# New order of work at both ends of a two-layer cross-attention kernel

## The chip, the cores and the metric

The kernel runs on one core of one Trainium2 chip. The metric is the device time of one execution in microseconds (us). The engines are named as the profile names them: PE is TensorE's matmul side and PEld its weight load, DVE is VectorE, ACT is ScalarE, POOL is GpSimd, SP is SyncE, which issues all the DMAs here. Each engine works through its own list of instructions in order; semaphores join the lists.

## The reference, cut to what matters

Four batches of 1024 rows `x` with 512 features attend to 64 context rows each, twice. All of it is float32.

```python
# layer 0 : one head
attn  = softmax(x @ ctx.T);  ti = attn @ ctx
h     = tanh(concat([x, ti]) @ trans_W + trans_b) + x
# layer 1 : 16 heads of 32
Q, K, V = split_heads(h @ Wq.T + bq), split_heads(ctx @ Wk.T + bk), split_heads(ctx @ Wv.T + bv)
a     = softmax(Q @ K.T / sqrt(32)) @ V
y     = h + merge_heads(a) @ Wo.T + bo
out   = (y - mean(y)) * rsqrt(var(y) + 1e-5) * gamma + beta
```

## The kernel before, in words

The 4096 rows go in 8 blocks of 512, a block in 4 tiles of 128 rows. Matmuls take each operand as a high part and a low part (`HI`, `LO`) and add three products (`split_products`, L408): ACT makes the high part, DVE or POOL subtracts it from the full value for the low part. So each operand takes a pair of steps, `x_split`, `h_split`, `q_split`, `attended_hi` and `attended_lo`, `probs_T_hi` and `probs_T_lo`, one on ACT and one on DVE or POOL, and TensorE waits for the second.

Every engine's list is written by hand: a set-up that also does layer 0 and the queries of block 0, then `step` once for block 0 (`has_prev` is false there), in a loop for the next blocks and once more for the last but one, then `finish`, which holds the output part of block 6 and the attention and output part of block 7. A `step` does layer 0 and the queries of the next block, and the softmax, attention and output of its own.

Three places matter here.

Start of block 1. In the set-up ACT and DVE split the x of block 1 (`x_split(first, 1, ...)`, four chunks, whose DMAs SP issues at L319) between the first two and the last two of the queries of block 0 (`q_split(first, 0, c)`). TensorE goes from the queries (L503) to `layer0_scores(first, 1)` (L443), which needs all of x, and to `attn_scores(first, 0, 0)`, which needs all four query chunks. In the first `step` ACT's list goes `probs_exp` of tile 1 (L774), `tanh` of chunk 0 (L749), `h_split` of chunk 0 (L753), `probs_T_hi` of tile 0 (L780), `probs_exp` of tile 2, `tanh` of chunks 1 and 2. `h_split` waits for DVE's `h_add` (L988). `probs_T_hi(0)` also waits for `v_scr_out`, the stores of V to scratch memory.

Statistics in `finish`. `residual_stats(st, t)` adds a tile of block 6's output to its residual and takes mean and variance by `bn_stats` and `bn_aggr` (L1072 to L1076); `residual7_stats(t)` does so for block 7 (L1167 to L1171). Between them DVE makes the low parts that TensorE waits for: `probs7_T_lo` (L1155) ahead of `attend7`, `attended7_lo` (L982) ahead of `output7`.

The end. Tiles 1 to 3 of block 7 are finished by DVE. `centred7` (L1202) makes (r - mean) * gamma and `scaled_result7` (L1211) makes that * rstd + beta, each a `scalar_tensor_tensor` with two tensors from SBUF. For tiles 2 and 3 `rstd` comes from ACT's square root (`deviation`, L880) and four steps of DVE on one column each (`root7`, L1193 to L1199), for tile 1 from POOL (`roots`). Tile 3 comes in two halves of 256 features. POOL meanwhile does the multiply by gamma and the add of beta of block 6 (`affine`, L1342 and L1344) and of block 7's tile 0 (`affine7`, L1404 and L1406). SP stores block 6's tiles, then tiles 1, 2 and 0 of block 7, then the halves of tile 3.

Of the kernel before, what the change touches and what calls it, by code (L numbers as in the profile page):

```python
# [27 lines left out]
ALU = mybir.AluOpType  # L28
# [59 lines left out]
def build(nc, xT, ctxT, w1, w2, wqT, wkT, wvT, woT, cols, rows, out):  # L88
# [7 lines left out]
    with ExitStack() as stack:  # L96
# [3 lines left out]
        def sem(name):  # L100
            return stack.enter_context(nc.semaphore(name))
# [73 lines left out]
        def flat(ap, n):  # L175
# [42 lines left out]
        centred7_done, root6_step, root6b_step, root7_step = (sem(n) for n in ("centred7_done", "root6_step", "root6b_step", "root7_step"))  # L218
        ROOT_STEPS = 9
        last_stored = sem("last_stored")  # L220
        sum7_step, av7, att7_hi, att7_lo, stats7_step = (
            sem(n) for n in ("sum7_step", "av7", "att7_hi", "att7_lo", "stats7_step"))
        x_lo, h_lo, p_norm, y_step = (sem(n) for n in ("x_lo", "h_lo", "p_norm", "y_step"))
# [26 lines left out]
        def _(sp):  # L250
# [133 lines left out]
                load_rows(Step(BLOCKS - 1), 0, t, r7)  # L384
            for t in range(TILES):
                store(Step(BLOCKS - 1), -1, t)
            for n, t in ((1, 1), (2, 2), (0, 0)):
                if n:
                    sp.wait_ge(last_tile_done, n)
                else:  # L390
                    sp.wait_ge(y_step, Step(BLOCKS).at(-1, PART))
                sp.dma_start(out[Step(BLOCKS).rows(-1, t * P, P), :], r7[:, t, :]).then_inc(r_free[t], 16)
            for half in range(2):
                features = slice(half * HALF, (half + 1) * HALF)
                sp.wait_ge(last_tile_done, 3 + half)
                sp.dma_start(out[Step(BLOCKS).rows(-1, 3 * P, P), features], r7[:, 3, features]).then_inc(last_stored, 16)
            for t in range(TILES):
                sp.wait_ge(r_free[t], PER_BLOCK * (BLOCKS if t < TILES - 1 else BLOCKS - 1))
            sp.wait_ge(last_stored, 32)
# [323 lines left out]
        def _(act):  # L723
# [75 lines left out]
            def step(st):  # L799
                prev = st.has_prev  # L800
                probs_exp(st, 0, 1)
                tanh(st, 1, 0)
                h_split(st, 1, 0)
                probs_T_hi(st, 0)
                probs_exp(st, 0, 2)
                tanh(st, 1, 1)
                tanh(st, 1, 2)
                h_split(st, 1, 1)
                probs_T_hi(st, 1)
                h_split(st, 1, 2)  # L810
# [126 lines left out]
            context_hi(K_PARTS, v_out[:, HI, 0, :], out_ps[1])  # L937
            for c in (0, 1):
                q_split(first, 0, c)
            x_split(first, 1, range(CHUNKS))  # L940
            for c in (2, 3):
                q_split(first, 0, c)
            h_bias(first, 0, 0)
            h_bias(first, 0, 1)
            scores0(first, 1)
# [15 lines left out]
        def _(dve):  # L961
# [102 lines left out]
                dve.wait_ge(h_biased, st.at(d, PART * (c + 1)))  # L1064
                dve.transpose(h_turn[:, :, c, :], hf[:, c, :].rearrange("p (j n) -> p j n", n=SQUARE)).then_inc(h_turned, PART)

            def residual_stats(st, t):
                if t == 0 and st.has_prev:
                    dve.wait_ge(ln_done, st.at(-1, PER_BLOCK))
                dve.wait_ge(out_proj, st.at(0, PART * (t + 1)))  # L1070
                dve.wait_ge(h_rows_in[t], st.at(0, PER_BLOCK))
                dve.tensor_tensor(r[:, t, :], out_ps[t % 2], r[:, t, :], ALU.add).then_inc(r_sum, PART)  # L1072
                dve.wait_ge(r_sum, st.at(0, PART * (t + 1)))
                dve.bn_stats(stats[:, t, :], r[:, t, :]).then_inc(ln_stats, PART // 2)
                dve.wait_ge(ln_stats, st.at(0, PART * t + PART // 2))
                dve.bn_aggr(mv[:, t, :], stats[:, t, :]).then_inc(ln_stats, PART // 2)  # L1076

            def step(st):
                sums(st, 0, 1)
# [39 lines left out]
            def finish(st):  # L1119
# [41 lines left out]
                        dve.wait_ge(att7_hi, CHUNKS * half + c // 2 * 2 + 2)  # L1161
                        biased_lo(act_s[:, LO, c, cols], att7_ps[half][c], bias[:, 3, c:c + 1], act_s[:, HI, c, cols]).then_inc(att7_lo, 1)

                def residual7_stats(t):
                    dve.wait_ge(out_proj, st.at(1, PART * (t + 1)))
                    dve.wait_ge(h_rows_in[t], st.at(1, PER_BLOCK))
                    dve.tensor_tensor(r7[:, t, :], out7_ps[t], r7[:, t, :], ALU.add).then_inc(r_sum, PART)  # L1167
                    dve.wait_ge(r_sum, st.at(1, PART * (t + 1)))
                    dve.bn_stats(stats7[:, t, :], r7[:, t, :]).then_inc(stats7_step, 1)
                    dve.wait_ge(stats7_step, 2 * t + 1)  # L1170
                    dve.bn_aggr(mv7[:, t, :], stats7[:, t, :]).then_inc(stats7_step, 1)  # L1171

                def last_residual7_stats():
                    t = TILES - 1
# [11 lines left out]
                    dve.wait_ge(stats7_step, 2 * t + (2 if t < TILES - 1 else 3))  # L1186
                    dve.tensor_scalar(var7[:, t:t + 1], mv7[:, t, 1:2], EPS, None, ALU.add).then_inc(var_made, 1)

                def root7(t):

                    tile, done = slice(t, t + 1), 4 * (t - 2)
                    dve.wait_ge(std_done, t - 1)
                    dve.reciprocal(rstd7[:, tile], std[:, tile]).then_inc(last_root_step, 1)  # L1193
                    dve.wait_ge(last_root_step, done + 1)
                    dve.tensor_scalar(ysq7[:, tile], rstd7[:, tile], rstd7[:, tile], -0.5, ALU.mult, ALU.mult).then_inc(last_root_step, 1)
                    dve.wait_ge(last_root_step, done + 2)
                    dve.tensor_scalar(ysq7[:, tile], ysq7[:, tile], var7[:, tile], 1.5, ALU.mult, ALU.add).then_inc(last_root_step, 1)
                    dve.wait_ge(last_root_step, done + 3)
                    dve.tensor_scalar(rstd7[:, tile], ysq7[:, tile], rstd7[:, tile], None, ALU.mult).then_inc(last_root_step, 1)  # L1199

                def centred7(t):
                    dve.scalar_tensor_tensor(out=r7[:, t, :], in0=r7[:, t, :], scalar=mv7[:, t, 0:1], in1=bcast[:, 0, :],  # L1202
# [2 lines left out]
                def scaled_result7(t, cols):  # L1205
                    dve.wait_ge(centred7_done, t)
                    if t == 1:
                        dve.wait_ge(root7_step, ROOT_STEPS)
                    else:
                        dve.wait_ge(last_root_step, 4 * (t - 1))  # L1210
                    dve.scalar_tensor_tensor(out=r7[:, t, cols], in0=r7[:, t, cols], scalar=rstd7[:, t:t + 1], in1=bcast[:, 1, cols],  # L1211
                                             op0=ALU.mult, op1=ALU.add).then_inc(last_tile_done, 1)

# [13 lines left out]
                shift7(2)  # L1227
                probs7_T_lo(0)
                sums7(2)
                residual_stats(st, 2)  # L1230
                probs7_T_lo(1)
                max7(3)
                shift7(3)
# [1 line left out]
                sums7(3)  # L1235
                attended7_lo(0, (2, 3))
                probs7_T_lo(2)
                residual_stats(st, 3)
                probs7_T_lo(3)
                residual7_stats(0)  # L1240
                residual7_stats(1)
                attended7_lo(1, range(CHUNKS))
                dve.wait_ge(rows_in, 16)
                dve.wait_ge(stats7_step, 4)
                centred7(1)
                residual7_stats(2)
                variance7(2)
                scaled_result7(1, slice(0, D))
                centred7(2)
                root7(2)  # L1250
                scaled_result7(2, slice(0, D))
                last_residual7_stats()
                variance7(3)
                centred7(3)
                root7(3)
                scaled_result7(3, slice(0, HALF))
                scaled_result7(3, slice(HALF, D))

            first = Step(0)
            for c in range(CHUNKS):  # L1260
# [25 lines left out]
            context_lo(K_PARTS, v_out[:, :, 0, :], out_ps[1])  # L1286
            for c in (0, 1):
                q_split(first, 0, c)
            x_split(first, 1, range(CHUNKS))
            for c in (2, 3):  # L1290
                q_split(first, 0, c)
            turn(first, 0, 0)
            turn(first, 0, 1)
            shifted(first, 0, 0)
# [10 lines left out]
        def _(pool):  # L1305
# [70 lines left out]
            def finish(st):  # L1376
# [22 lines left out]
                    pool.wait_ge(step, 8)  # L1399
                    pool.tensor_tensor(shift[:, tiles], minus_mean[:, 0:n], rstd[:, tiles], ALU.mult).then_inc(step, 1)  # L1400

                def affine7(t):
                    pool.wait_ge(ln_done, st.at(1, PART * (t + 1)))
                    pool.tensor_tensor(r7[:, t, :], r7[:, t, :], bcast[:, 0, :], ALU.mult).then_inc(y_step, PART // 2)  # L1404
                    pool.wait_ge(y_step, st.at(1, PART * t + PART // 2))
                    pool.tensor_tensor(r7[:, t, :], r7[:, t, :], bcast[:, 1, :], ALU.add).then_inc(y_step, PART // 2)  # L1406

                norm7(0)
                norm7(1)
# [9 lines left out]
                roots(4, 6, root7_step)  # L1419
                affine(st, 0, 2)  # L1420
                affine(st, 0, 3)
                affine7(0)
# [58 lines left out]
```

## Time and profile before

| | us |
|---|---|
| median of 3 runs (lowest, highest) | 468.33 (467.91, 468.35) |
| the profiled execution's own time | 467.71 |
| its span, first to last instruction | 465.6 |
| PE busy | 449.4 (97%) |
| DVE busy | 364.7 (78%) |
| ACT busy | 240.1 (52%) |
| POOL busy | 232.9 (50%) |

The profile is of the one execution of 467.71 us; its span leaves 2.1 us around it. Times in rows count from the span's start. The mean granted TensorE clock was 0.993 of full speed. PE's share of the span is an average over a start, eight blocks and an end, so it does not say how much of either end is waiting; the timelines do.

### The profile page before, as it was taken

How to read it: one execution, taken by the hardware profiler on the slowest of the kernel's cores; microseconds unless marked ns; L12 is line 12 of the kernel's file. 1: busy time of each engine (PE TensorE's matmuls, PEld its weight loads, DVE VectorE, ACT ScalarE, POOL GpSimd, SP SyncE). 2: the span in 40 equal slices, each digit the busy share in tenths (PEclk: the TensorE clock that was granted, in tenths of full speed). 3: DMA queues.
4: the chain of work that ended last, by engine and by line, in shares of the span. 5: the costliest groups of instructions: out<-in, count | busy, mean ns of one | idle time of the engine just before them, and what ended most of it. 6: DMA issues, size and time to landing. Idle time of an engine off the chain costs nothing.

```text
span 465.6 us, 7329 instructions
## 1 busy us (share of the span) xinstructions
PE 449.4 (97%) x2340; PEld 375.6 (81%) x2340; DVE 364.7 (78%) x527; ACT 240.1 (52%) x385; POOL 232.9 (50%) x236
## 2 busy tenths in 40 slices
PE   8999998999999999999999999999999999999991
PEld 7888787788887888788887888878887888888780
DVE  5884797769885897769886798668886798788977
ACT  6664636832478126841468135851469225755541
POOL 2031066321568337681558428681458517653586
PEclk9999999999999999999999999999999999999997
DMA  7999047531042540526033350526024350047013
GB/s 268 349 297 231 10 109 163 181 73 20 2 123 81 132 96 12 178 67 152 0 79 124 107 118 0 158 90 158 1 49 156 98 106 2 23 144 197 1 45 136
DMA packets 58268, 50.44 MB, mean 108 GB/s; under 512 B 23680, under 2 KB 40832, under 8 KB 58240
## 3 DMA queue, kind: packets, MB, share of 16 engines
q1 hardware_dynamic: 58240, 50.09, 38.5%
q8 instruction: 14, 0.23, 0.2%
q14 instruction: 14, 0.11, 0.1%
HBM read 28.58 MB, written 20.97 MB: 106 GB/s over the span
## 4 chain that ended last, share of the span: by engine, by line
PE 76%; DVE 7%; SPq 5%; issue 3%; ACT 3%; DMA 3%; POOL 1%; DVEq 0%; ACTq 0%; POOLq 0%
PE acc L408 26%; PE out_ps L408 25%; PE sc_ps L408 13%; PE pT_ps L529 4%; PE pT_ps L443 2%; SPq L310 2%; DMA r<-w 2%; DMA xf<-xT 1%; PE acc L485 1%; PE acc L486 1%; SPq L314 1%; ACT pT_s L780 1%; DVE pT_s L1053 1%; SPq L282 1%; DVE xf L1202 1%
## 5 line engine op out<-in xcount | busy, mean ns | idle before, releaser
L1319 POOL TENSOR_TENSOR s<-s,rden 128x1024 f32<-128x1024 f32 x28 | 58.1, 2076 | 127.9 <-DVE rden L1048 127.9
L408 PE MATMUL acc<-x_s,w_s 128*128 128x512 f32 x384 | 96.2, 398 | 0.0
L408 PE MATMUL out_ps<-wo_s,act_s 128*128 128x512 f32 x360 | 91.3, 399 | 0.5 <-DVE act_s L982 0.4
L408 PEld LDWEIGHTS acc<-x_s,w_s 128*128 128x128 f32 x384 | 70.4, 188 | 15.4
L408 PEld LDWEIGHTS out_ps<-wo_s,act_s 128*128 128x128 f32 x360 | 65.6, 188 | 14.5 <-issue 0.6
L774 ACT ACTIVATE s<-s 128x1024 f32<-128x1024 f32 x28 | 29.7, 1062 | 75.3 <-DVE s L1037 75.3
L408 PEld LDWEIGHTS sc_ps<-k_bd,q_s 128*128 128x128 f32 x360 | 46.8, 190 | 3.6 <-DVE q_s L982 1.0
L408 PE MATMUL out_ps<-act_s,wq_s 128*128 128x512 f32 x192 | 48.2, 400 | 0.3 <-DVE act_s L992 0.3
L408 PE MATMUL sc_ps<-k_bd,q_s 128*128 128x256 f32 x360 | 48.0, 283 | 0.5 <-DVE q_s L982 0.5
L408 PE MATMUL acc<-act_s,wq_s 128*128 128x512 f32 x192 | 47.9, 398 | 0.0
L1342 POOL TENSOR_TENSOR r<-r,bcast 128x512 f32<-128x512 f32 x28 | 36.5, 1304 | 20.8 <-ACT r L796 20.8
L1053 DVE TENSOR_TENSOR pT_s<-pT_ps,pT_s 128x1024 fp32r<-128x1024 f32 x28 | 33.8, 1206 | 15.4 <-ACT pT_s L780 15.4
L408 PEld LDWEIGHTS out_ps<-act_s,wq_s 128*128 128x128 f32 x192 | 35.4, 188 | 8.9 <-DVE act_s L992 0.9
L408 PEld LDWEIGHTS acc<-act_s,wq_s 128*128 128x128 f32 x192 | 35.5, 188 | 8.1
L1313 POOL TENSOR_TENSOR act_s<-hf,act_s 128x512 fp32r<-128x512 f32 x24 | 31.1, 1296 | 17.4 <-ACT act_s L753 17.4
L1344 POOL TENSOR_TENSOR r<-r,bcast 128x512 f32<-128x512 f32 x28 | 37.0, 1321 | 4.0
L988 DVE TENSOR_TENSOR hf<-hf,xf 128x512 f32<-128x512 f32 x32 | 31.2, 974 | 8.8 <-ACT hf L749 8.8
L1309 POOL TENSOR_TENSOR x_s<-xf,x_s 128x512 fp32r<-128x512 f32 x24 | 30.3, 1296 | 14.0 <-ACT x_s L743 14.0
L780 ACT CAST pT_s<-pT_ps 128x1024 fp32r<-128x1024 f32 x28 | 28.2, 1007 | 16.9 <-PE pT_ps L529 16.9
L753 ACT CAST act_s<-hf 128x512 fp32r<-128x512 f32 x32 | 19.8, 620 | 31.4 <-DVE hf L988 31.1
L1037 DVE TENSOR_TENSOR s<-sc_ps,mx 128x1024 f32<-128x1024 f32 x28 | 34.3, 1225 | 1.0
L1046 DVE TENSOR_REDUCE den<-s 128x16 f32<-128x1024 f32 x28 | 33.7, 1204 | 0.4 <-issue 0.4
(166 smaller groups left out, 758.7 us busy)
## 6 DMA issues: line engine op xcount, KB each, us to landing
h_scr<-h_turn SPq DMA_DIRECT2D x32, 256.0 KB, 4.8
r<-h_scr SPq DMA_DIRECT2D x28, 256.0 KB, 2.8
out<-r SPq DMA_DIRECT2D x28, 256.0 KB, 2.0
xf<-xT SPq DMA_DIRECT2D x6, 1024.0 KB, 5.5
xf<-xT SPq DMA_DIRECT2D x8, 256.0 KB, 4.9
cw_b<-cw_scr SPq DMA_DIRECT2D x6, 256.0 KB, 3.9
hf<-w SPq DMA_DIRECT2D x4, 256.0 KB, 3.9
h_turn<-wkT SPq DMA_DIRECT2D x4, 256.0 KB, 5.7
```

The source lines that it names most:

```text
L408: mm = pe.matmul(out_ap, stat(a, k), mov(b, k), start=first and k == ks[0] and j == 0, stop=last and k == ks[-1] and j == 2)
L774: act.activation(s[:, t % S_BUFS, :], s[:, t % S_BUFS, :], ACT.Exp, scale=SCALE).then_inc(exp_done, PART)
L780: act.copy(pT_s[:, HI, :, t * P:(t + 1) * P], pT_ps[:, :].rearrange("p (j n) -> p j n", j=PAIRS)).then_inc(pT_hi, PART)
L988: dve.tensor_tensor(h, h, xf[:, c, :], ALU.add).then_inc(h_sum, PART)
L1037: dve.tensor_tensor(by_head(s[:, t % S_BUFS, :]), by_head(sc_ps[:, :]), mx[:, t, :].unsqueeze(2).to_broadcast((P, HEADS, KEYS)), ALU.subtr ...
L1046: dve.tensor_reduce(den[:, t, :], by_head(s[:, t % S_BUFS, :]), AX_X, ALU.add).then_inc(softmax_step, SUM - SUB)
L1053: dve.tensor_tensor(pT_s[:, LO, :, t * P:(t + 1) * P], pT_ps[:, :].rearrange("p (j n) -> p j n", j=PAIRS), hi, ALU.subtract).then_inc(pT_l ...
L1309: pool.tensor_tensor(x_s[:, LO, c, :], xf[:, c, :], x_s[:, HI, c, :].bitcast(F32), ALU.subtract).then_inc(x_lo, PART)
L1313: pool.tensor_tensor(act_s[:, LO, c, :], hf[:, c, :], act_s[:, HI, c, :].bitcast(F32), ALU.subtract).then_inc(h_lo, PART if c < CHUNKS - 2 ...
L1319: pool.tensor_tensor(p, p, rden[:, t, :].unsqueeze(2).to_broadcast((P, HEADS, KEYS)), ALU.mult).then_inc(p_norm, PART)
L1342: pool.tensor_tensor(r[:, t, :], r[:, t, :], bcast[:, 0, :], ALU.mult).then_inc(y_step, PART // 2)
L1344: pool.tensor_tensor(r[:, t, :], r[:, t, :], bcast[:, 1, :], ALU.add).then_inc(y_step, PART // 2)
```

## The change

At the start ACT and DVE split two chunks of x, then query chunk 2, then the other two chunks of x, then query chunk 3. In the first `step` alone ACT copies the transposed probabilities of tile 0 (`probs_T_hi`) ahead of `h_split` of chunk 0. In `finish` the statistics of block 6's tile 2 and of block 7's tile 1 are taken later than their residual sums. Behind tile 1 of block 7, the sums and statistics of tile 3 now come ahead of the centring and scaling of tile 2; the inverse deviations of tiles 2 and 3 are made together on two columns, by a reciprocal and three operations with two tensors; tile 3 is scaled and stored ahead of tile 2, and tile 0 last. Of tile 0's add of beta, POOL does one half and DVE the other.

```diff
 SP, end of the list
-            for n, t in ((1, 1), (2, 2), (0, 0)):
...
+            store7(1)
             for half in range(2):
...
+            sp.wait_ge(last_tile_done, 4)
+            store7(2)
+            sp.wait_ge(tile0_done, 2)
+            store7(0)
 ACT, step
-                h_split(st, 1, 0)
+                if prev:
+                    h_split(st, 1, 0)
                 probs_T_hi(st, 0)
+                if not prev:
+                    h_split(st, 1, 0)
 ACT and DVE, set-up
-            x_split(first, 1, range(CHUNKS))
-            for c in (2, 3):
-                q_split(first, 0, c)
+            x_split(first, 1, (0, 1))
+            q_split(first, 0, 2)
+            x_split(first, 1, (2, 3))
+            q_split(first, 0, 3)
 DVE, finish (residual and row_stats, residual7 and stats7_of are the two halves of the old helpers)
-                def root7(t):
...
+                def roots7():
+                    tiles = slice(2, TILES)
+                    y, half_y2 = rstd7[:, tiles], ysq7[:, tiles]
+                    dve.wait_ge(std_done, 2)
+                    dve.reciprocal(y, std[:, tiles]).then_inc(last_root_step, 1)
+                    dve.wait_ge(last_root_step, 1)
+                    dve.scalar_tensor_tensor(out=half_y2, in0=y, scalar=-0.5, in1=y, op0=ALU.mult, op1=ALU.mult).then_inc(last_root_step, 1)
+                    dve.wait_ge(last_root_step, 2)
+                    dve.tensor_tensor(half_y2, half_y2, var7[:, tiles], ALU.mult).then_inc(last_root_step, 1)
+                    dve.wait_ge(last_root_step, 3)
+                    dve.scalar_tensor_tensor(out=y, in0=half_y2, scalar=1.5, in1=y, op0=ALU.add, op1=ALU.mult).then_inc(last_root_step, 1)
...
-                residual_stats(st, 2)
+                residual(st, 2)
                 probs7_T_lo(1)
...
                 probs7_T_lo(2)
+                row_stats(st, 2)
                 residual_stats(st, 3)
                 probs7_T_lo(3)
                 residual7_stats(0)
-                residual7_stats(1)
-                attended7_lo(1, range(CHUNKS))
+                residual7(1)
+                attended7_lo(1, (0, 1))
+                stats7_of(1)
+                attended7_lo(1, (2, 3))
...
                 scaled_result7(1, slice(0, D))
-                centred7(2)
-                root7(2)
-                scaled_result7(2, slice(0, D))
                 last_residual7_stats()
                 variance7(3)
+                centred7(2)
                 centred7(3)
-                root7(3)
+                roots7()
                 scaled_result7(3, slice(0, HALF))
                 scaled_result7(3, slice(HALF, D))
+                scaled_result7(2, slice(0, D))
+                dve.wait_ge(scaled_0, 1)
+                dve.tensor_tensor(r7[:, 0, HALF:], r7[:, 0, HALF:], bcast[:, 1, HALF:], ALU.add).then_inc(tile0_done, 1)
 POOL, finish
-                    pool.tensor_tensor(r7[:, t, :], r7[:, t, :], bcast[:, 1, :], ALU.add).then_inc(y_step, PART // 2)
+                    pool.tensor_tensor(r7[:, 0, 0:HALF], r7[:, 0, 0:HALF], bcast[:, 1, 0:HALF], ALU.add).then_inc(tile0_done, 1)
```

## Rows read from the trace of the kernel before

**Rows 1.** Windows: busy us of each engine from 84 to 430 us (stretch, length; PE, PEld, DVE, ACT, POOL; clock)

```profile
84.00:430.00 346.00, 345.41 (x1780) 288.33 (x1779) 273.39 (x379) 178.33 (x282) 184.44 (x171) 1.00 0.34 91
```

**Rows 2.** Timeline of PE at the start (start, us, instruction, idle before and its releaser)

```profile
51.47 1.69 PE L408 MATMUL sc_ps<-k_bd,q_s 128*128 128x256 f32 x12 [0.53 <-DVE q_s L982]
...
65.99 1.04 PE L529 MATMUL pT_ps<-ident,s 128*128 128x128 f32 x8
...
73.01 1.06 PE L529 MATMUL pT_ps<-ident,s 128*128 128x128 f32 x8 [1.28 <-DVE pT_s L1053]
...
83.03 1.67 PE L408 MATMUL out_ps<-act_s,wq_s 128*128 128x512 f32 x6 [0.34 <-DVE act_s L992]
```

**Rows 3.** Timeline of ACT at the start

```profile
49.20 1.26 ACT L757 ACTIVATE q_s<-acc,bias 128x512 fp32r<-128x512 f32 x2
...
70.00 0.62 ACT L753 CAST act_s<-hf 128x512 fp32r<-128x512 f32 x1 [4.23 <-DVE hf L988]
70.53 1.01 ACT L780 CAST pT_s<-pT_ps 128x1024 fp32r<-128x1024 f32 x1
```

**Rows 4.** Timeline of DVE at the start

```profile
49.40 0.69 DVE L978 TENSOR_TENSOR x_s<-xf,x_s 128x512 fp32r<-128x512 f32 x1 [0.28 <-ACT x_s L743]
50.01 1.40 DVE L982 SCALAR_TENSOR_TENSOR q_s<-acc,bias,q_s 128x512 fp32r<-128x512 f32 x2
...
75.19 1.36 DVE L988 TENSOR_TENSOR hf<-hf,xf 128x512 f32<-128x512 f32 x1
```

**Rows 5.** Timeline of POOL at the start

```profile
74.71 1.30 POOL L1313 TENSOR_TENSOR act_s<-hf,act_s 128x512 fp32r<-128x512 f32 x1 [2.40 <-ACT act_s L753]
75.96 2.36 POOL L1319 TENSOR_TENSOR s<-s,rden 128x1024 f32<-128x1024 f32 x1
```

**Rows 6.** Timeline of SP's DMA issues at the start

```profile
66.19 2.62 SPq L263 DMA_DIRECT2D v_bd<-v_scr  x4
```

**Rows 7.** Timeline of PE in `finish`

```profile
434.89 3.11 PE L408 MATMUL sc_ps<-pT_s,v_bd 128*128 128x256 f32 x24 [0.42 <-issue]
...
449.26 3.04 PE L408 MATMUL out_ps<-wo_s,act_s 128*128 128x512 f32 x12 [0.40 <-DVE act_s L982]
```

**Rows 8.** Timeline of ACT in `finish`

```profile
431.75 1.02 ACT L860 CAST pT_s<-pT_ps 128x1024 fp32r<-128x1024 f32 x1 [1.28 <-PE pT_ps L616]
```

**Rows 9.** Timeline of DVE in `finish`

```profile
432.66 0.69 DVE L1074 BATCH_NORM_STATS2 stats<-r 128x6 f32<-128x512 f32 x1
...
444.40 1.23 DVE L1155 TENSOR_TENSOR pT_s<-pT_ps,pT_s 128x1024 fp32r<-128x1024 f32 x1 [0.89 <-ACT pT_s L860]
...
454.15 0.75 DVE L1211 SCALAR_TENSOR_TENSOR xf<-xf,rstd,bcast 128x512 f32<-128x512 f32 x1
454.81 1.76 DVE L1202 SCALAR_TENSOR_TENSOR xf<-xf,mv,bcast 128x512 f32<-128x512 f32 x1
...
456.68 0.21 DVE L1195 TENSOR_SCALAR ysq<-rstd 128x1 f32<-128x1 f32 x1
...
458.17 0.42 DVE L1179 TENSOR_TENSOR xf<-sc_ps,xf 128x256 f32<-128x256 f32 x1
...
460.18 0.96 DVE L1202 SCALAR_TENSOR_TENSOR xf<-xf,mv,bcast 128x512 f32<-128x512 f32 x1
...
462.06 0.88 DVE L1211 SCALAR_TENSOR_TENSOR xf<-xf,rstd,bcast 128x256 f32<-128x256 f32 x2
```

**Rows 10.** Timeline of POOL in `finish`

```profile
454.26 1.77 POOL L1344 TENSOR_TENSOR r<-r,bcast 128x512 f32<-128x512 f32 x1
455.99 1.70 POOL L1342 TENSOR_TENSOR r<-r,bcast 128x512 f32<-128x512 f32 x1
...
459.33 1.26 POOL L1404 TENSOR_TENSOR xf<-xf,bcast 128x512 f32<-128x512 f32 x1
```

**Rows 11.** DMA issues from 425 us to the end (issues, KB each, median us to landing)

```profile
out<-xf SPq DMA_DIRECT2D x3, 256.0 KB, 2.3
out<-xf SPq DMA_DIRECT2D x2, 128.0 KB, 2.0
```

More of the change, by code:

```diff
@@ L220, in build @@
         last_stored = sem("last_stored")
+        scaled_0, tile0_done = sem("scaled_0"), sem("tile0_done")
         sum7_step, av7, att7_hi, att7_lo, stats7_step = (
@@ L386, in _, with store7 @@
                 store(Step(BLOCKS - 1), -1, t)
-            for n, t in ((1, 1), (2, 2), (0, 0)):
[L388 to L391, printed above, removed]
+            def store7(t):
                 sp.dma_start(out[Step(BLOCKS).rows(-1, t * P, P), :], r7[:, t, :]).then_inc(r_free[t], 16)
+            sp.wait_ge(last_tile_done, 1)
+            store7(1)
             for half in range(2):
                 features = slice(half * HALF, (half + 1) * HALF)
-                sp.wait_ge(last_tile_done, 3 + half)
+                sp.wait_ge(last_tile_done, 2 + half)
                 sp.dma_start(out[Step(BLOCKS).rows(-1, 3 * P, P), features], r7[:, 3, features]).then_inc(last_stored, 16)
+            sp.wait_ge(last_tile_done, 4)
+            store7(2)
+            sp.wait_ge(tile0_done, 2)
+            store7(0)
             for t in range(TILES):
@@ L1065, in turn, with residual @@
                 dve.transpose(h_turn[:, :, c, :], hf[:, c, :].rearrange("p (j n) -> p j n", n=SQUARE)).then_inc(h_turned, PART)
-            def residual_stats(st, t):
+            def residual(st, t):
                 if t == 0 and st.has_prev:
@@ L1072, in residual_stats, with row_stats @@
                 dve.tensor_tensor(r[:, t, :], out_ps[t % 2], r[:, t, :], ALU.add).then_inc(r_sum, PART)
+            def row_stats(st, t):
                 dve.wait_ge(r_sum, st.at(0, PART * (t + 1)))
@@ L1076, in residual_stats @@
                 dve.bn_aggr(mv[:, t, :], stats[:, t, :]).then_inc(ln_stats, PART // 2)
+            def residual_stats(st, t):
+                residual(st, t)
+                row_stats(st, t)
             def step(st):
@@ L1162, in attended7_lo, with residual7 @@
                         biased_lo(act_s[:, LO, c, cols], att7_ps[half][c], bias[:, 3, c:c + 1], act_s[:, HI, c, cols]).then_inc(att7_lo, 1)
-                def residual7_stats(t):
+                def residual7(t):
                     dve.wait_ge(out_proj, st.at(1, PART * (t + 1)))
@@ L1167, in residual7_stats, with stats7_of @@
                     dve.tensor_tensor(r7[:, t, :], out7_ps[t], r7[:, t, :], ALU.add).then_inc(r_sum, PART)
+                def stats7_of(t):
                     dve.wait_ge(r_sum, st.at(1, PART * (t + 1)))
@@ L1171, in residual7_stats @@
                     dve.bn_aggr(mv7[:, t, :], stats7[:, t, :]).then_inc(stats7_step, 1)
+                def residual7_stats(t):
+                    residual7(t)
+                    stats7_of(t)
                 def last_residual7_stats():
@@ L1187, in variance7 @@
                     dve.tensor_scalar(var7[:, t:t + 1], mv7[:, t, 1:2], EPS, None, ALU.add).then_inc(var_made, 1)
-                def root7(t):
[L1191 to L1199, printed above, removed]
+                def roots7():
[9 more added lines that the diff above has]
+                    dve.scalar_tensor_tensor(out=y, in0=half_y2, scalar=1.5, in1=y, op0=ALU.add, op1=ALU.mult).then_inc(last_root_step, 1)
                 def centred7(t):
@@ L1209, in scaled_result7 @@
                     else:
-                        dve.wait_ge(last_root_step, 4 * (t - 1))
+                        dve.wait_ge(last_root_step, 4)
                     dve.scalar_tensor_tensor(out=r7[:, t, cols], in0=r7[:, t, cols], scalar=rstd7[:, t:t + 1], in1=bcast[:, 1, cols],
@@ L1288, in _ @@
                 q_split(first, 0, c)
-            x_split(first, 1, range(CHUNKS))
-            for c in (2, 3):
-                q_split(first, 0, c)
+            x_split(first, 1, (0, 1))
+            q_split(first, 0, 2)
+            x_split(first, 1, (2, 3))
+            q_split(first, 0, 3)
             turn(first, 0, 0)
@@ L1400, in roots, with affine7_0 @@
                     pool.tensor_tensor(shift[:, tiles], minus_mean[:, 0:n], rstd[:, tiles], ALU.mult).then_inc(step, 1)
[L1402 to L1405, printed above, removed]
-                    pool.tensor_tensor(r7[:, t, :], r7[:, t, :], bcast[:, 1, :], ALU.add).then_inc(y_step, PART // 2)
+                def affine7_0():
+                    pool.wait_ge(ln_done, st.at(1, PART))
+                    pool.tensor_tensor(r7[:, 0, :], r7[:, 0, :], bcast[:, 0, :], ALU.mult).then_inc(scaled_0, 1)
+                    pool.wait_ge(scaled_0, 1)
+                    pool.tensor_tensor(r7[:, 0, 0:HALF], r7[:, 0, 0:HALF], bcast[:, 1, 0:HALF], ALU.add).then_inc(tile0_done, 1)
                 norm7(0)
@@ L1421, in finish @@
                 affine(st, 0, 3)
-                affine7(0)
+                affine7_0()
             for i, v in enumerate((EPS, -0.5, 0.5, 1.5, 0.0)):
```

## The prediction, made before the changed kernel ran

> **What bounds the kernel now.** I read the windows by engine first, to see where TensorE waits at all. From 84 to 430 us it is busy for 345.41 of 346 us [rows 1]: the blocks are bound by its matmuls, their order is not touched, and whatever is gained before 84 us goes through them unchanged. So the question falls into two: how much earlier TensorE reaches its row at 83.03 us, and how the 36 us from 430 us on end. For the first I read the timeline of TensorE for its idle brackets, then the timelines of ACT, DVE and POOL to find what those brackets wait for. For the second I read the same four timelines from 430 us, above all DVE against POOL, since TensorE has no work in the last ten.
>
> A change of 0.2% is 0.94 us of 468.33, and about what a measurement of this kernel can tell from none. Sums are made on the profiled execution, whose 467.71 us lie 0.6 below the median; I carry the difference over to the median.
>
> **Start, first gap: x and queries of block 0.** TensorE idles 0.53 us before the scores of block 0 at 51.47, released by DVE's low part of the queries [rows 2]. In ACT's order chunks 2 and 3 of the queries come as a pair at 49.20, behind all of x [rows 3]; DVE's pair runs from 50.01 to 51.41, behind its last x chunk (49.40 to 50.09) [rows 4]. In the new order chunk 2 goes into the pause in which both engines wait for the third x chunk's transfer. Left behind x is one query chunk: ACT 49.20 to 49.85 (half of 1.26), DVE 50.01 to 50.7 (half of 1.40). TensorE can start at about 50.8 in place of 51.47, and it is free by about 50.9, so the gap closes: 0.55 to 0.65, I take 0.6. No instruction is added. If the x transfer came later, the last x chunk would set this point in both kernels, so the cover is DMA time that both share.
>
> **Start, second gap: ACT held by h.** TensorE idles 1.28 us before the transposes at 73.01, for DVE's low part of the probabilities of tile 0 [rows 2]. Their input was ready when the transposes of 65.99 ended, at 67.03 [rows 2], but in ACT's list the copy stands behind `h_split` of chunk 0, which waited 4.23 us for DVE and began at 70.00; the copy ran from 70.53 to 71.54 [rows 3]. Moved ahead it runs in that wait, 67.0 to 68.0 (the 0.6 not yet taken off), so the 1.28 us go. What is late next decides. Behind the copy on ACT stand the exp of tile 2 and `tanh` of chunks 1 and 2, on which DVE's `h_add` and, through h of chunk 3, the query matmuls at 83.03 hang [rows 2]. They come forward by the copy's step in the list, 0.9 us (1.01 less the overlap of 0.1 between neighbours). TensorE itself gains more, some 2 us by the transposes and the projection after them, and then waits again at h of chunk 3. So the lesser number counts: 0.9.
>
> The copy also waits for the stores of V to scratch. SP had waited for the same semaphore and issued the loads behind it at 66.19 [rows 6], so they had landed by then, 0.8 before 67.03. That wait stays hidden; even if it lasted until 68.3, the copy would end before h arrives.
>
> Start in sum: 0.6 + 0.9 = 1.5 us, passed on by the blocks [rows 1].
>
> **The statistics in `finish`.** Times from here are on the clock of before, the 1.5 left aside. TensorE idles 0.42 ahead of block 7's first attention matmuls [rows 7], which wait for `probs7_T_lo(1)`. Its high part was ready at 432.77 [rows 8], while DVE was in the statistics of tile 2, 0.69 for `bn_stats` from 432.66 and an aggregate after it [rows 9]. Deferred, the low part starts at once and all of the 0.42 goes. The statistics land in front of tile 3's residual, where DVE had 0.89 idle before 444.40 [rows 9]; their 0.87 fit, with ACT's copy 0.42 earlier, but with little to spare. Without that cover `attend7(1)` would be up to 0.4 late.
>
> The second gap is 0.40 before 449.26, for DVE's low parts of chunks 0 and 1 [rows 7]. Deferring tile 1's statistics removes it. But they now stand in front of chunks 2 and 3, which makes these late by my estimate 0.3 at the third group of products. So of 0.82 some 0.5 stays for the end of TensorE. POOL's last chain, which starts from tile 3's probabilities, comes 0.42 forward and loses about 0.1 again since its third `roots` waits for the late statistics: 0.3.
>
> **The end.** Here POOL and DVE exclude each other, which the rows show exactly. An affine pass takes 1.26 alone and a two-tensor pass of DVE 0.75. The pass of POOL at 454.26 took 1.77, to 456.03, behind DVE's of 454.15; DVE's of 454.81 ran to 456.57, so its 0.75 began at 455.82, 0.2 before POOL's end; POOL's of 455.99 ran to 457.69, so its 1.26 began 0.15 before DVE's end; DVE's 0.96 from 460.18 fits POOL's end at 460.59 the same way [rows 9, 10]. Whoever waits goes next. Passes on one tensor, the `tensor_scalar` of 456.68 among them (0.21), ran undisturbed inside POOL's pass [rows 9, 10].
>
> By this rule the new order runs so. Tile 1 is scaled from 453.65 to 454.4. Tile 3's sums take the 2.0 of before (458.17 to 460.18) from 454.3 on, since TensorE is through by 454.6: to 456.3. They read PSUM or one tensor, so POOL is free meanwhile: its passes end at 455.5 and 456.75. Centring tile 2 runs 456.55 to 457.3, POOL to 458.4, centring tile 3 458.2 to 458.95, POOL's multiply of tile 0 458.8 to 460.05. ACT's square root is done by 456.7 beside this.
>
> Then the joint root, four steps. The reciprocal has one input. The other three now have two tensors, of two columns. No row shows such a pass so small. Bounds: undisturbed, 0.21 as the `tensor_scalar`, so all done by 459.75; or shut out like every two-tensor pass in the rows, so the second step waits for POOL to 460.05, the third fits in, the fourth waits for POOL's half add (0.65) until 460.85. I take the second, being nearest in its operands. After it POOL has nothing left: tile 3's halves take 0.88 [rows 9], to 461.8, tile 2 0.67 to 462.45, the half add of tile 0 0.4 to 462.85. Before, DVE ended at 462.06 + 0.88 = 462.94 [rows 9]. So DVE ends 0.1 earlier. The last store is now a whole tile (2.3 us to land) in place of half a tile (2.0) [rows 11]: +0.3. SP's queue has the earlier stores out by then, as each of the last four waits for its own result. The end in sum: +0.2, within -0.5 (the small steps undisturbed: halves of tile 3 460.35 and 461.15, end 462.15) and +0.6 (a race for the port lost once more).
>
> The Trainium skill (SBUF — State Buffer, section on the two separate sides) says that DVE with two SBUF inputs and GpSimd share one port pair as an exclusive lock, held for a whole instruction. The rows agree for the wide passes, 1.76 against 0.75; by that rule the three small steps are shut out and the end is +0.2, by the 0.21 of the one-tensor steps it is -0.5.
>
> **Sum.** -1.5 + 0.2 = -1.3: span 464.3, that execution 466.4, the median 467.0.
>
> **Rivals.**
> 1. The small steps pass undisturbed. For it: one-column steps took 0.21 inside a POOL pass. Against: those have one tensor. -1.5 - 0.5 = -2.0: 466.3.
> 2. The change doesn't do what it says at the first gap: TensorE stays bound there by the scores of x, or what it gains is given back before 73 us to the statistics chain on DVE. For it: the last x chunk is ready only at 50.09 [rows 4]. -0.7: 467.6. A worse end of +0.6 gives the same.
> 3. Slower: the port turns against `h_add` of chunk 2. At 75.19 it waits for POOL's `h_split` of 74.71 and takes 1.36; POOL's normalisation of tile 2, 1.9 long, follows only afterwards (2.36 from 75.96) [rows 4, 5]. If DVE asks more than 0.6 later against POOL than it did (behind POOL's release at 75.8), the normalisation goes first and `h_add` waits 1.85 longer, on the chain that sets 83.03. Both are released by the same `h_add` of chunk 1, which speaks against it. -1.3 + 1.85 = +0.55, up to +1.0 with a bad end: 468.9.
>
> **How the numbers follow.** Forecast 0.5 (467.0, own range 466.7 to 467.5), rival 1 0.25, rival 2 0.18, rival 3 0.07. Faster by over 0.2%, below 467.39: most of the forecast, 0.43, and all of rival 1: 0.68. Within: 0.07, rival 2 and most of rival 3: 0.29. Slower by over 0.2%, above 469.27: 0.03. The range reaches from rival 1 with 0.4 of spread, 465.9, to rival 2 with as much, 468.0; it leaves out rival 3 and the edges.
>
> **What would show it.** At the start: no bracket before the scores near 50.85, ACT's copy ahead of `h_split`, the transposes of tile 1 near 71, and the query matmuls of 83.03 at 81.5 with an idle bracket ahead of them; every later row up to 430 us shifted by the same 1.5. In `finish`: no bracket before the first `attend7`, about 0.1 before the first output of tile 2. At the end: the durations of the three two-column steps, 0.2 or up to 1.0, decide between forecast and rival 1. I am wrong if the shift at 83 us is not that at 430 us, if one of the deferred statistics shows up as a bracket of TensorE, or if POOL's passes end later than the sums above.

## The result, and the profile after

| | before | changed |
|---|---|---|
| median, us (16 runs each) | 468.15 | 466.59 |
| lowest to highest | 467.61 to 468.54 | 465.85 to 467.44 |
| span of the profiled execution | 465.6 | 464.7 |

The ratio is 0.9969, 95% interval 0.9961 to 0.9977: faster by 0.31%, some 1.5 us, where 467.0 and the range 465.9 to 468.0 had been forecast. The total agrees. On the way to it the step of the first gap failed and others missed the opposite way, which only the experiments show. The two profiled executions took 467.71 and 466.49 us, 1.2 apart, and 0.9 of that lies in their spans; the remaining 0.3 lies outside and is taken up with the sum.

Windows of the changed kernel, of the same length as before and moved by 1.5 us: the blocks take what they took [rows 1].

```profile
82.50:428.50 346.00, 345.43 (x1776) 288.21 (x1776) 273.23 (x379) 177.78 (x281) 183.69 (x171) 1.00 0.33 91
```

TensorE at the start, changed kernel, against [rows 2]:

```profile
49.72 2.02 PE L447 MATMUL pT_ps<-x_s,ctx_b 128*128 128x512 f32 x8
51.57 1.70 PE L412 MATMUL sc_ps<-k_bd,q_s 128*128 128x256 f32 x12
...
71.67 1.03 PE L533 MATMUL pT_ps<-ident,s 128*128 128x128 f32 x8
...
79.43 1.06 PE L533 MATMUL pT_ps<-ident,s 128*128 128x128 f32 x8 [0.64 <-DVE pT_s L1061]
...
82.23 1.66 PE L412 MATMUL out_ps<-act_s,wq_s 128*128 128x512 f32 x6 [0.34 <-DVE act_s L1000]
```

Both brackets of before are gone, 0.53 ahead of the scores and 1.28 ahead of the transposes, and a new one of 0.64 stands at 79.43, where TensorE is now ahead of DVE. But read the first line too. In the kernel before it is this, with ACT's last x chunk ahead of it:

```profile
48.67 0.62 ACT L743 CAST x_s<-xf 128x512 fp32r<-128x512 f32 x1 [0.35 <-DMA xf<-xT]
```

```profile
48.90 2.04 PE L443 MATMUL pT_ps<-x_s,ctx_b 128*128 128x512 f32 x8
```

The scores of x began at 48.90 and begin here at 49.72: this execution was 0.82 us late before anything that the change touches. The late thing is a weight that the set-up loads (ACT waits for its last chunk until 9.25 us here). So an absolute time compares two set-ups. Three marks on TensorE take that out: A, the first of the scores of x of block 1; B, the first of the scores of block 0; C, the query matmuls that wait for h of chunk 3; and the end of the span.

| us | A | A to B | B to C | C to the end |
|---|---|---|---|---|
| before | 48.90 | 2.57 | 31.56 | 382.57 |
| changed | 49.72 | 1.85 | 30.66 | 382.47 |
| difference | +0.82 | -0.72 | -0.90 | -0.10 |

The sum is the -0.9 between the spans. Spans are given to 0.1 us, so `C to the end` is good to about 0.05. ACT at the start, changed kernel, against [rows 3]:

```profile
47.77 1.13 ACT L747 CAST x_s<-xf 128x512 fp32r<-128x512 f32 x2
...
67.26 1.02 ACT L784 CAST pT_s<-pT_ps 128x1024 fp32r<-128x1024 f32 x1 [1.37 <-PE pT_ps L533]
70.11 0.62 ACT L757 CAST act_s<-hf 128x512 fp32r<-128x512 f32 x1 [1.84 <-DVE hf L996]
70.64 1.05 ACT L778 ACTIVATE s<-s 128x1024 f32<-128x1024 f32 x1
```

The first of these rows holds the last two x chunks; it matters further on. The copy at 67.26 runs in the time in which ACT waited for h, and the exp of tile 2 begins 0.53 after h's split does; before, the copy of 1.01 stood between the two [rows 3]. `finish` on TensorE, against [rows 7]:

```profile
433.56 3.03 PE L412 MATMUL sc_ps<-pT_s,v_bd 128*128 128x256 f32 x24
...
447.54 3.16 PE L412 MATMUL out_ps<-wo_s,act_s 128*128 128x512 f32 x12
```

No bracket is left, and its last matmul ends 371.32 us after C, 372.09 before. The end on DVE, then on POOL, against [rows 9, 10]:

```profile
452.54 0.85 DVE L1232 SCALAR_TENSOR_TENSOR xf<-xf,rstd,bcast 128x512 f32<-128x512 f32 x1
453.31 0.41 DVE L1199 TENSOR_TENSOR xf<-sc_ps,xf 128x256 f32<-128x256 f32 x1
...
455.31 2.64 DVE L1223 SCALAR_TENSOR_TENSOR xf<-xf,mv,bcast 128x512 f32<-128x512 f32 x2
457.88 0.15 DVE L1214 RECIPROCAL rstd<-std 128x2 f32<-128x2 f32 x1
458.06 1.02 DVE L1216 SCALAR_TENSOR_TENSOR ysq<-rstd 128x2 f32<-128x2 f32 x1
459.12 0.16 DVE L1218 TENSOR_TENSOR ysq<-ysq,var 128x2 f32<-128x2 f32 x1
459.32 0.57 DVE L1220 SCALAR_TENSOR_TENSOR rstd<-ysq,rstd 128x2 f32<-128x2 f32 x1
460.01 1.54 DVE L1232 SCALAR_TENSOR_TENSOR xf<-xf,rstd,bcast 128x256 f32<-128x256 f32 x3
461.47 0.42 DVE L1282 TENSOR_TENSOR xf<-xf,bcast 128x256 f32<-128x256 f32 x1
```

```profile
455.88 1.53 POOL L1370 TENSOR_TENSOR r<-r,bcast 128x512 f32<-128x512 f32 x1
457.37 1.70 POOL L1430 TENSOR_TENSOR xf<-xf,bcast 128x512 f32<-128x512 f32 x1
459.15 0.72 POOL L1432 TENSOR_TENSOR xf<-xf,bcast 128x256 f32<-128x256 f32 x1
```

The step of two columns at 458.06 takes 1.02 us: it ends at 459.08, with POOL's multiply of 512 columns (459.07). The next slips in before POOL's half add; the last waits for that, 459.89 against 459.87. The 2.64 for two centring passes hold some 1.2 us of waiting, as a pass alone is 0.75.

### The profile page after: what moved, and what is told of

Same layout as the page of the kernel before. It is cut to its first block, busy times and chain, and to the rows that moved or that the text cites. A ratio compares the mean times of both kernels' runs of the same rounds, so it can differ in the third digit from the quotient of the medians.

```text
span 464.7 us, 7324 instructions
## 1 busy us (share of the span) xinstructions
PE 449.8 (97%) x2340; PEld 376.5 (81%) x2340; DVE 364.9 (79%) x524; ACT 240.0 (52%) x385; POOL 232.2 (50%) x236
## 4 chain that ended last, share of the span: by engine, by line
PE 85%; DVE 6%; issue 3%; ACT 2%; DMA 1%; POOL 1%; SPq 1%; DVEq 0%; ACTq 0%; POOLq 0%
PE acc L412 31%; PE out_ps L412 28%; PE sc_ps L412 14%; PE pT_ps L533 4%; PE pT_ps L447 3%; PE acc L489 2%; PE acc L490 2%; DMA hf<-w 1%; DVE pT_s L1061 1%; ACT pT_s L784 1%; PE pT_ps L412 1%; DVE xf L1223 1%; PE pT_ps L458 1%; PE pT_ps L620 1%; DVE hf L996 1%
```

## The experiments

The marks are those of each kernel's profiled execution; ratios are against the kernel before, on the same chip.

| kernel | ratio (95%) | A to B | B to C | C to the end |
|---|---|---|---|---|
| `e1_start_only` | 0.9978 (0.9967 to 0.9989) | 1.86 | 30.66 | 382.47 |
| `e2_alternate_only` | 0.9994 (0.9985 to 1.0003) | 1.86 | 31.56 | 382.64 |
| `e3_copy_only` | 0.9977 (0.9968 to 0.9986) | 1.86 | 30.68 | 382.57 |
| `e4_end_only` | 0.9990 (0.9981 to 0.9999) | 1.86 | 31.56 | 382.50 |
| `e5_roots_one_tensor` | 0.9963 (0.9950 to 0.9977) | 1.85 | 30.66 | 382.06 |
| `e6_affine_early` | 0.9972 (0.9960 to 0.9984) | 1.86 | 30.65 | 382.47 |
| `e7_stats_in_place` | 0.9983 (0.9974 to 0.9992) | 1.86 | 30.67 | 383.22 |
| `e0_changed` | 0.9967 (0.9955 to 0.9980) | 1.86 | 30.67 | 382.36 |
| `e8_late_x` | 0.9996 (0.9987 to 1.0005) | 1.86 | 31.58 | 382.53 |
| `e9_late_x_alternate` | 1.0000 (0.9991 to 1.0009) | 1.85 | 31.59 | 382.58 |
| `e10_rows_in_psum` | 0.9929 (0.9916 to 0.9943) | 1.86 | 30.65 | 380.29 |
| `e11_later_x` | 1.0013 (1.0004 to 1.0023) | 2.61 | 31.57 | 382.53 |

**The changed kernel once more.** 

> The changed kernel once more, on the same chip as the three beside it, for the scatter of the marks: A to B 1.85, B to C 30.66, C to the end 382.5 again within 0.1; what differs between executions is the time before A, where the first loads land. If C to the end moves by 0.3 or more, differences of that size in the other runs mean nothing.

 C to the end came out 0.11 lower than in the first profile, 382.36, and A at 49.31. So the marks repeat to about 0.1, while A scatters from 48.90 to 50.43 over all these profiles.

**The parts.** `e1` has the edits of ACT, DVE at the start and the end of before, `e2` and `e3` one of the two each, `e4` the rest.

```diff
 e1 and e2, ACT and DVE, set-up
-  x_split(first, 1, range(CHUNKS))
-  for c in (2, 3):
-      q_split(first, 0, c)
+  x_split(first, 1, (0, 1))
+  q_split(first, 0, 2)
+  x_split(first, 1, (2, 3))
+  q_split(first, 0, 3)
 e1 and e3, ACT, step
-  h_split(st, 1, 0)
+  if prev:
+      h_split(st, 1, 0)
   probs_T_hi(st, 0)
+  if not prev:
+      h_split(st, 1, 0)
```

`e1`: 

> Both edits of the start, the end as before. Three marks of TensorE cut the span: A, the first matmul of x's scores of block 1 (48.90 us before); B, the first of the scores of block 0 (51.47); C, the query matmuls that wait for h of chunk 3 (83.03). Before: A to B 2.57, B to C 31.56, C to the end 382.57; changed kernel 1.85, 30.66, 382.47. Theory, the start alone makes the gain: A to B 1.85, B to C 30.66, C to the end 382.5, so about -1.6 us by the marks, whatever the set-up ahead of A does. Rival, part of the gain needs the new end (the blocks or the end give the shift back to an end that is as late as before): C to the end grows to 383 or more, and the time falls by less than 1.

`e2`: 

> Only x and queries of block 0 alternate; the copy of the probabilities stays behind h, the end is as before. Theory, the two gaps add up, since all that follows hangs on the scores of block 0: A to B 1.85, B to C 31.56 as before, C to the end 382.6: -0.7 us. Rival, the first gap alone is given back, since h hangs on DVE's statistics chain: A to B 1.85, B to C up to 32.2, time within 0.2 of before.

`e3`: 

> Only the copy of tile 0's probabilities ahead of h in the first step; x and queries and the end as before. Theory: A to B 2.57, B to C 30.66, C to the end 382.6: -0.9 us. Rival, the copy counts with its whole bracket of 1.28 us, or only in company with the first edit: B to C 30.3, or 31.2 and more.

`e4`: 

> Only the edits in finish (deferred statistics, last tile first, joint root, split add); the start as before. Theory, the end brings next to nothing: A to B 2.57, B to C 31.56, C to the end 382.4 to 382.8, and of the three two-column steps of the joint root two take 0.5 to 1.0 us since POOL holds the port. Rival, the end is worth half a microsecond or more, hidden so far behind the scatter of single executions: C to the end 382.0 or less and a time 0.1% below before, clear of its interval.

The copy is worth what was forecast: B to C 30.68 with it and 31.56 without, and 0.23% of the time by itself. Both edits of the start together (`e1`) give no more, 0.22% or some 1.0 us, where 1.6 had been expected. The end by itself (`e4`) changes C to the end by 0.07, the theory, with 1.03, 0.16 and 0.57 us for the small steps. Yet its time fell by 0.10%, some 0.5 us, with an interval clear of none, which was the rival's sign. The two fit together, as most of that fall lies outside the span: time less span is 1.81 us on average in `e4` and 2.16 in the kernel before beside it. The surprise is A to B. `e3` and `e4` have the old order of x and queries, and still 1.86, without a bracket. Here is `e3`, first ACT, then TensorE:

```profile
47.86 0.62 ACT L743 CAST x_s<-xf 128x512 fp32r<-128x512 f32 x1 [0.67 <-DMA xf<-xT]
48.38 0.68 ACT L757 ACTIVATE q_s<-acc,bias 128x512 fp32r<-128x512 f32 x1
49.95 0.69 ACT L757 ACTIVATE q_s<-acc,bias 128x512 fp32r<-128x512 f32 x1 [0.89 <-PE acc L408]
```

```profile
49.69 2.02 PE L443 MATMUL pT_ps<-x_s,ctx_b 128*128 128x512 f32 x8
51.55 1.71 PE L408 MATMUL sc_ps<-k_bd,q_s 128*128 128x256 f32 x12
```

The last x chunk was taken 1.83 us ahead of A, so query chunk 2 was split in good time behind it, and ACT then waited 0.89 for TensorE. In the profile of before the chunk was taken at 48.67, 0.23 ahead of A. The gap of 0.53 belonged to that execution, to a late transfer and an early set-up. The same holds the other way for the changed kernel and `e2`: ACT took the last chunk some 1.4 us ahead of A in both, so their A to B of 1.85 does not show what the new order does to a gap.

**Is the gap the chunk's lateness?** Three kernels that make it late, by issuing its load behind loads of K, with the old order (`e8`, `e11`) and the new (`e9`).

```diff
 e8 and e9, SP (e11: load_k(0) whole, then the chunk)
-  for c in range(CHUNKS): ... xf[:, c, :] ...
+  for c in range(CHUNKS - 1): load_x1(c)
   sp.wait_ge(zeroed, 2)
   sp.wait_ge(k_scr_out, 16 * BATCHES)
-  load_k(0)
+  load_k(0, (0, 1))
+  load_x1(CHUNKS - 1)
+  load_k(0, (2, 3))
```

`e8`: 

> The kernel before, with the load of block 1's last x chunk issued after two loads of K in place of ahead of them, about 1.3 us later. In the profile of before the chunk was there at 48.60 and A to B was 2.57; in the runs with the same order of x and queries but an earlier chunk (47.4 to 47.9) it was 1.86 without any bracket. Theory, the first gap exists only where the last x chunk comes late against TensorE: with the chunk at 48.5 to 49.5 A to B is 2.2 to 2.8 again, with a bracket ahead of the scores of block 0 that DVE releases. Rival, the 2.57 was another accident of that one execution: 1.86 here too.

`e9`: 

> The same late chunk, with x and queries of block 0 alternating as in the changed kernel. Theory, the new order takes the chunk's lateness off the path: A to B 1.85 to 2.0 where the old order had 2.2 or more, and 0.3 to 0.8 us less time than the late chunk with the old order. Rival, the order is of no consequence and the chunk itself holds the scores of x or of block 0: A to B as in the run with the old order.

In `e8` the chunk was taken at 49.24, as late as was meant, but the set-up was late too, A at 50.33: 1.09 ahead, and no bracket. `e9` had it 0.76 ahead and none either. The pair told nothing apart; both times are that of before.

`e11`: 

> The kernel before with the load of the last x chunk behind all four loads of K, about 2.6 us later than before. So far ACT took that chunk at 48.67 with A at 48.90 (0.23 ahead of A; A to B 2.57 with a bracket) and at 49.24 with A at 50.33 (1.09 ahead; A to B 1.86, none). Theory, in the old order the scores of block 0 follow the chunk by 2.8 us when it comes less than about 0.95 ahead of A, since both last query chunks stand behind it on ACT and DVE: with the chunk at or behind A, B is 2.7 to 2.9 after ACT takes it, A to B 2.6 or more, with a bracket that DVE's queries release. Rival, TensorE is held by the scores of x and not by the queries: no bracket released by the queries, B 2.0 to 2.2 after ACT takes the chunk.

Its ACT, then TensorE:

```profile
49.81 0.62 ACT L746 CAST x_s<-xf 128x512 fp32r<-128x512 f32 x1 [1.22 <-DMA xf<-xT]
50.33 1.26 ACT L760 ACTIVATE q_s<-acc,bias 128x512 fp32r<-128x512 f32 x2
```

```profile
49.99 2.08 PE L446 MATMUL pT_ps<-x_s,ctx_b 128*128 128x512 f32 x8
52.60 1.70 PE L411 MATMUL sc_ps<-k_bd,q_s 128*128 128x256 f32 x12 [0.52 <-DVE q_s L985]
```

The chunk 0.18 ahead of A gives the bracket again, 0.52, with the same releaser, and B 2.79 after the chunk against 2.80 in the profile of before. Both query chunks stand behind it, ACT's as a pair. So the old order had a gap with the chunk 0.18 and 0.23 ahead of A and none from 1.09 on; 2.8 less the 1.86 from A to B without a gap puts the edge at some 0.95, an estimate. That the new order closes it for a chunk so late was not run; `e9` with 0.76 ahead, where by that estimate the old order would leave 0.2, is weak evidence.

**The port at the end.** `e5` makes the last three steps of the joint root one column at a time, with one tensor:

```diff
-  dve.scalar_tensor_tensor(out=half_y2, in0=y, scalar=-0.5, in1=y, op0=ALU.mult, op1=ALU.mult)
+  for t in tiles: dve.tensor_scalar(ysq7[:, c], rstd7[:, c], rstd7[:, c], -0.5, ALU.mult, ALU.mult)
...
```

> The changed kernel with the three last steps of the joint root as one-column steps with one tensor and scalars from a column, six in place of three; all else as changed. In the changed kernel these steps took 1.02, 0.16 and 0.57 us, against POOL's multiply and half add of tile 0. Theory, two tensors shut a step out whatever its size: the six steps take 0.15 to 0.25 each, none waits, but the wide passes behind them then meet POOL's two passes instead; the DVE list ends some 0.4 to 0.7 us earlier counted from TensorE's last matmul, C to the end 381.8 to 382.1. Rival, the long steps are waits for semaphores or latency of small operations, not for the port: the steps stay 0.4 or more in the sum of the same places, and C to the end stays 382.4.

DVE in `e5`:

```profile
458.74 0.34 DVE L1217 TENSOR_SCALAR ysq<-rstd 128x1 f32<-128x1 f32 x2
459.11 0.33 DVE L1222 TENSOR_SCALAR ysq<-ysq,var 128x1 f32<-128x1 f32 x2
459.48 0.33 DVE L1227 TENSOR_SCALAR rstd<-ysq,rstd 128x1 f32<-128x1 f32 x2
459.92 1.97 DVE L1240 SCALAR_TENSOR_TENSOR xf<-xf,rstd,bcast 128x256 f32<-128x256 f32 x3
```

Six steps take 1.0 where three took 1.75, none waits for POOL, and part of the gain is paid in the wide passes behind them, 1.97 for 1.54, which now meet the half add. C to the end falls by 0.3 to 0.4: the theory held. But the kernel is no faster, 466.48 us against 466.46 of `e0` on the same chip: time less span is 2.18 us on average here and 1.83 in `e0`, so what the span gained was lost outside it.

`e6` brings POOL's work on block 6 forward:

```diff
 POOL, finish: new order (DVE: scaled_result7(1) behind centred7(3); ACT: normalise_tail(0), (1) ahead of attended7_hi(0, 0))
+  norm7(0); norm7(1); roots(0, 2, ...); norm7(2); affine(st, 0, 0); norm7(3); affine(st, 0, 1)
+  roots(2, 4, ...); affine(st, 0, 2); roots(4, 6, ...); affine(st, 0, 3); affine7_0()
```

> The changed kernel with POOL's work on block 6 brought forward into its idle times (the root of tiles 0 and 1 ahead of normalising tile 2, the affine passes of tiles 0 to 2 ahead of where they stood; ACT normalises tiles 0 and 1 before its first attended chunk; tile 1 of block 7 is scaled after the sums of tile 3). Same passes, other order. Theory, the end is set by POOL's queue and the port, not by TensorE or DVE's own work: POOL ends 1 to 1.5 us earlier counted from C, and C to the end falls to 380.8 to 381.5, the time to about 1.2 us below the changed kernel. Rival, DVE's own list behind TensorE's last matmul sets the end: C to the end 382.2 to 382.6, no difference to the changed kernel.

C to the end is that of the changed kernel, within the rival's range, and the time is no better; but the edit did not do to POOL what the theory needs, so it settles nothing. POOL, then DVE:

```profile
447.67 1.29 POOL L1368 TENSOR_TENSOR r<-r,bcast 128x512 f32<-128x512 f32 x1 [1.80 <-ACT r L882]
...
454.84 1.82 POOL L1370 TENSOR_TENSOR r<-r,bcast 128x512 f32<-128x512 f32 x1
```

```profile
457.13 1.75 DVE L1232 SCALAR_TENSOR_TENSOR xf<-xf,rstd,bcast 128x512 f32<-128x512 f32 x1
```

POOL waited 1.80 for ACT's normalisation, so it ended only 0.4 earlier from C (377.22 for 377.64), and tile 1's scaling, moved into the crowd, took 1.75. Behind TensorE's last matmul POOL still had four passes and DVE one wide pass more, and DVE ended where it had, 379.63 us after C for 379.66.

`e7` takes the statistics where they stood before.

```diff
-  residual(st, 2)
+  residual_stats(st, 2)
...
-  row_stats(st, 2)
   residual_stats(st, 3)
...
-  residual7(1)
-  attended7_lo(1, (0, 1))
-  stats7_of(1)
-  attended7_lo(1, (2, 3))
+  residual7_stats(1)
+  attended7_lo(1, range(CHUNKS))
```

> The changed kernel with both deferred statistics put back at their residual sums. Theory, they gave TensorE about 0.6 us (its last matmul from C) and POOL 0.3, and as POOL and the port set the end, the end loses 0.2 to 0.4: C to the end 382.7 to 382.9, with TensorE's bracket of 0.4 back ahead of block 7's first attention and of the output of tile 2. Rival, TensorE's end passes through in full: C to the end 383.0 or more. Other rival, nothing hangs on it: 382.5.

TensorE in `e7`:

```profile
434.38 3.10 PE L412 MATMUL sc_ps<-pT_s,v_bd 128*128 128x256 f32 x24 [0.43 <-issue]
...
448.75 3.05 PE L412 MATMUL out_ps<-wo_s,act_s 128*128 128x512 f32 x12 [0.37 <-DVE act_s L990]
```

C to the end is 383.22, 0.75 to 0.86 more than with them deferred: the first rival. TensorE's two brackets, 0.8 together, pass through to the end in full. Without the deferral the rest of the new end would be slower than the old one from C to the end, 383.22 against 382.57.

`e10` tests the port itself. A pass that reads one tensor from PSUM has only one SBUF tensor left.

```diff
 ACT, between normalise_tail(3) and normalise_tail(TILES); the one-tensor root is in too
+  act.wait_ge(att7_lo, 2 * CHUNKS)
+  for i in range(2):
+      act.copy(acc[i], bcast[:, i, :]).then_inc(rows_copied, 1)
 DVE, centred7 of tiles 2 and 3, scaled_result7, half add of tile 0
-  in1=bcast[:, 0, :]      in1=bcast[:, 1, cols]      bcast[:, 1, HALF:]
+  in1=acc[0]              in1=acc[1][:, cols]        acc[1][:, HALF:]
```

> The changed kernel with the one-tensor root, and with gamma and beta copied by ACT into two free PSUM banks after tile 1's centring, so that DVE's last passes (centring tiles 2 and 3, scaling tiles 1 to 3, the half add of tile 0) read one tensor from SBUF and one from PSUM. POOL's passes stay as they are. Theory, the end is set by the port that POOL and DVE share: now neither waits, each wide pass of DVE takes 0.75 and of POOL 1.27, the list of DVE ends 1.5 to 2 us earlier counted from C, and C to the end falls from 382.4 to 380.5 to 381. It would then be faster than both kernels, by about 0.35% against before more than the changed kernel is. Rival, DVE's list is bound by its own work and by waits for ACT and POOL's results: C to the end 381.9 to 382.1, as with the one-tensor root alone.

DVE in `e10`, then POOL:

```profile
454.58 1.39 DVE L1237 SCALAR_TENSOR_TENSOR xf<-xf,mv,acc 128x512 f32<-128x512 f32 x2
...
456.08 0.33 DVE L1222 TENSOR_SCALAR ysq<-rstd 128x1 f32<-128x1 f32 x2
...
457.26 1.53 DVE L1246 SCALAR_TENSOR_TENSOR xf<-xf,rstd,acc 128x256 f32<-128x256 f32 x3
458.71 0.41 DVE L1297 TENSOR_TENSOR xf<-acc,xf 128x256 f32<-128x256 f32 x1
```

```profile
454.95 1.26 POOL L1385 TENSOR_TENSOR r<-r,bcast 128x512 f32<-128x512 f32 x1
456.18 1.26 POOL L1445 TENSOR_TENSOR xf<-xf,bcast 128x512 f32<-128x512 f32 x1
```

Two centring passes take 1.39 in place of 2.64, and POOL's wide passes beside them 1.26 each. C to the end falls to 380.29, by 2.1 to 2.2; 1.8 of it against `e5`, which has the same root. Ratio 0.9929, 464.25 us: faster than both kernels, as its interval touches neither 1 nor that of the changed kernel. The Trainium skill (SBUF — State Buffer, Who interferes with whom) says that a DVE instruction with at most one SBUF input, outside the two-port modes, does not contend with GpSimd. This run agrees, 1.39 against 2.64.

## Why the prediction was right or wrong, step by step

- **First gap, 0.6: the step that failed.** It read a bracket of one execution as a property of the order. In the profile that it was read from, the bracket was there, but of the four profiles with the old order that followed only the one with a transfer made very late had it. The 0.72 by which A to B differs between the first two profiles looks like the forecast and is not the edit's: the chunk came 0.23 ahead of A in one and 1.4 in the other. On its own the edit changed the time by -0.06%, interval -0.15 to +0.03, and beside the copy it added nothing (`e1` 0.22%, `e3` 0.23%). The sentence that a later transfer would be "cover that both share" missed what decides: the chunk's landing against A settles whether there is anything to gain, and where it came late (`e11`) the queries released TensorE. Whether the new order closes such a gap stays open. Rival 2 named this step, with another reason.
- **Second gap, 0.9: right**, 0.88 to 0.90 by the marks, and by the lesser number, as said: TensorE gained more at the transposes of 73.01 and waited again, 0.64 at 79.43 for the low part of tile 1's probabilities, which stands in DVE's list behind `h_add` of chunk 2, and 0.34 at C for h of chunk 3, as before. The wait for V's stores stayed hidden. The blocks passed the shift on.
- **Statistics: right in kind, too small.** Both brackets went, and TensorE's last matmul came 0.77 earlier from C where 0.5 was put. The stall of 0.3 put at the third group of products came to some 0.1 at most: the row of 447.54 takes 3.16 where 449.26 took 3.04. POOL's last passes came 0.47 earlier from C where 0.3 was put.
- **The joint root: right**, pass by pass. The three small steps took 1.02, 0.16 and 0.57; worked out had been a wait to POOL's end, one that fits in, and a wait for the half add. Rival 1 falls.
- **The end, +0.2: measured -0.1.** DVE's last pass ended 0.25 earlier from C (0.1 forecast) and what follows it took some 0.2 longer (0.3 forecast). So half of the missing 0.3 lies ahead of DVE's end, where the statistics gave more than was put, and the rest behind it, at the last store.
- **The sum.** -1.3 was forecast for the span and carried over to the median as it was. The marks give -0.9 and -0.1 to -0.2, so about -1.1 in the span. The runs give -1.08 to -1.83, in the middle -1.5.
- **Time outside the span**, a term that the sum put at nothing, is the difference. An execution's time less its span is 2.10 to 2.21 us in each of the 85 executions of the kernel before for which both are listed, and 1.77 to 1.88 in each of the 22 of the changed kernel, 0.3 less. With it the sum is about -1.4, and nothing is left that needs the first gap. The 0.3 is saved in every kernel with the joint root on two columns (`e4`, `e6` and `e7` too) and in no other: `e1` to `e3` keep the 2.15, and with the one-tensor root `e5` and `e10` are back at 2.18. The profile counts 524 instructions of DVE in the first and 527 in the others; what the time is spent on, no run shows.
- **The total.** How often the chunk comes late in executions without a profile stays open; `e2` allows -0.7 to +0.1 us for it. The forecast total was partly luck: the first gap gave nothing that the runs can tell from none where 0.6 was put, and the end with 0.3 and the time outside with another 0.3 made up for it.
- **Rival 3, the port turned against `h_add`**, did not come: that pass took 1.35 here and 1.36 before [rows 4].

## What to carry to other kernels

A bracket ahead of an instruction that waits for a transfer is a sample of one execution: ask for the margin between the transfer and the engine, and look at a second profile, before it goes into a sum. Cut the span at marks on the bounding engine, so that a late first load doesn't hide or fake a gain, and compare the time outside the span as well: 0.3 of the 1.5 us gained here lay there. Where VectorE and GpSimd work side by side at the end of a kernel, count the passes that take two tensors from SBUF, small ones as fully as wide ones; one operand of each wide pass, moved to a free PSUM bank, took 1.8 us off the span here, where the whole change took some 1.1.

## What the runs showed of the hardware that was not expected

- An operation on two columns with two SBUF tensors waited as long for POOL as a wide one: 1.02 us where the next such step took 0.16, as a wide pass took 1.76 in place of 0.75 [rows 9].
- Small passes of POOL held VectorE up little: with POOL's root steps under way its centring of tile 1 took 0.74, but the POOL step that met it took 0.44 in place of 0.20.
- The set-up, waiting for its first loads, moves the whole kernel: the scores of x began anywhere from 49.10 to 50.43 us in the eight profiles that share the set-up of the changed kernel and its order of loads.
- Time outside the span is not a constant: 1.8 us or 2.15 us by the kernel, on the same chip (`e0` 1.83, `e5` 2.18).
